# Normed attention rebuilt on row groups: four heads' scores in four PSUM banks

## The diff under test

K and Q weights are centred once, at the start, so the projections come out centred and the centring of each element goes. The per-head weight and bias move from GpSimd to the scale and bias of ScalarE's copies out of PSUM, after the transpose; these copies write the keys twice, once with the even heads' columns of each pair scaled and the odd ones zero, once the reverse (`parity`). A head's scores are then a matmul of 32 rows, and four of them go to four row groups and four PSUM banks, which each round uses again; the values go to four column groups. `sm`, `p`, `den` have four buffers in place of two. The projections' banks are shared: `mix` takes x transposed, V and the output; `kq` takes K and Q and their transposes; one `tr` bank in place of two. Stages of an element are spread over more elements: x, K, Q, squares and the power are two elements ahead, normalising and transposing two rounds behind the scores, the values three, the output two elements behind.

```diff
-    pe.wait_ge(*kd_done.at(n, r // 2 + 1))
-    pe.wait_ge(*mx_done.at(n, 4 * r - 4))
-    pe.matmul(sc[r % 2][0:S, 0:4 * S], qT[:, u, r // 2, :], kd[:, u, 4 * r:4 * r + 4, :],
-              start=True, stop=True).then_inc(sc_done.sem, 1)
+    pe.wait_ge(*mx_done.at(n, 4 * r))
+    for j in range(4):
+        rows = slice(32 * j, 32 * j + 32)
+        pe.matmul(sc[j][0:S, 0:S], qT[rows, u, r // 2, :], kz[rows, u, r // 2, r % 2, :],
+                  start=True, stop=True).then_inc(sc_done.sem, 1)
...
-    mm = pe.matmul(ov[32 * (g % 4):32 * (g % 4) + 32, (g // 4) * S:(g // 4 + 1) * S],
-                   vm[:, u, h, :], pT[:, r % 2, j * S:(j + 1) * S], start=(j % 2 == 0), stop=(j % 2 == 1))
+    mm = pe.matmul(ov[32 * j:32 * j + 32, half_heads * S:(half_heads + 1) * S],
+                   vm[:, u, 8 * half_heads + 2 * j + e, :], pT[:, r % 2, j * S:(j + 1) * S],
+                   start=(e == 0), stop=(e == 1))
...
     def squares(m, u):
+        act.activation(c[:, u, :], kq[0:S, :], ACT.Copy)
+        act.activation(sq[:, :], kq[0:S, :], ACT.Square).then_inc(sq_done.sem, 1)
...
     def copy_kq(m, u):
+        for e in range(2):
+            act.activation(kz[:, u, :, e, :], kq[:, 0:KD * S].rearrange("p (k s) -> p k s", s=S), ACT.Identity,
+                           bias=kb[:, e:e + 1], scale=kw[:, e:e + 1])
+        act.activation(qT[:, u, :, :].rearrange("p k s -> p (k s)"), kq[:, KD * S:2 * KD * S], ACT.Identity,
+                       bias=lns[:, 3:4], scale=lns[:, 2:3]).then_inc(qk_done.sem, 1)
...
     def maxima(m, u, r):
+        dve.wait_ge(*exp_done.at(n, 4 * r - 12))
         for j in range(4):
+            stand(dve, turns, *sc_done.at(n, 4 * r + j + 1))
+            dve.tensor_tensor_reduce(sm[:, r, j, :], sc[j][0:S, 0:S], cm[:, :], -1 / 4, 3e38, ALU.add, ALU.min,
+                                     nb[:, r, j:j + 1]).then_inc(mx_done.sem, 1)
...
+    # GpSimd: affine() and part_heads() are gone
+    def sequence(m, u):
+        if there(m, u, 2):
+            root(*shift(m, u, 2))
+        if there(m, u, -2):
+            norm(*shift(m, u, -2))
...
+    # TensorE
+    def sequence(m, u):
+        for r in range(4):
+            if there(m, u, (r + 1) // 4) and r < 3:
+                scores(*lag(m, u, r, -1))
+            if r == 2 and there(m, u, 1):
+                turn_kq(*shift(m, u, 1), ahead=there(m, u, 2))
+            if there(m, u, (r - 2) // 4):
+                turn(*lag(m, u, r, 2))
+            if there(m, u, (r - 3) // 4):
+                values(*lag(m, u, r, 3))
+            if r == 0 and there(m, u, 2):
+                turn_x(*shift(m, u, 2))
+            if r == 1 and there(m, u, 2):
+                project_kq(*shift(m, u, 2))
+            if r == 1 and there(m, u, -2):
+                project_out(*shift(m, u, -2))
+            if r == 3 and there(m, u, 1):
+                scores(*shift(m, u, 1), 0)
+                project_v(*shift(m, u, 1), ahead=there(m, u, 2))
```

More of the change, by code:

```diff
@@ L1301, in normed_attention @@
         wkq = a.sb("wkq", [P, KD, 2 * D])
+        wsum = a.sb("wsum", [P, KD * HH])
         wv = a.sb("wv", [P, KD, D])
         wu = a.sb("wu", [P, KD, D])
-        lw = a.sb("lw", [P, 2 * D])
-        lb = a.sb("lb", [P, 2 * D])
+        lns = a.sb("lns", [P, 4])
+        par = a.sb("par", [P, 2])
+        kw = a.sb("kw", [P, 2])
+        kb = a.sb("kb", [P, 2])
         cm = a.sb("cm", [S, S])
-        hm = a.sb("hm", [P, HC])
         ident = a.sb("ident", [P, P])
@@ L1311, in normed_attention @@
         xr = a.sb("xr", [S, 2, D])
-        xT = a.sb("xT", [P, KD * S])
-        total = a.sb("total", [S, HH])
-        mean = a.sb("mean", [S, HH])
+        xT = a.sb("xT", [P, 2, KD * S])
         c = a.sb("c", [S, 2, 2 * D])
         sq = a.sb("sq", [S, 2 * D])
-        total2 = a.sb("total2", [S, HH])
+        total = a.sb("total", [S, HH])
         rs = a.sb("rs", [S, HH])
-        kT = a.sb("kT", [P, KD, S])
+        kz = a.sb("kz", [P, 2, KD, 2, S])
         qT = a.sb("qT", [P, 2, KD, S])
-        kd = a.sb("kd", [P, 2, H, S])
         vm = a.sb("vm", [S, 2, H, 2 * HD])
[L1323 to L1327, removed]
+        sm = a.sb("sm", [S, 4, 4, S])
+        nb = a.sb("nb", [S, 4, 4])
+        p = a.sb("p", [S, 4, 4, S])
+        den = a.sb("den", [S, 4, 4])
+        rec = a.sb("rec", [S, 4, 4])
         pT = a.sb("pT", [S, 2, 4 * S])
@@ L1335, in normed_attention @@
         xn = a.sb("xn", [S, 2, D])
-        proj = [a.psum(f"proj{n}") for n in range(2)]
-        sc = [a.psum(f"sc{n}") for n in range(2)]
-        tr = [a.psum(f"tr{n}") for n in range(2)]
+        mix = a.psum("mix")
+        kq = a.psum("kq")
+        sc = [a.psum(f"sc{j}") for j in range(4)]
+        tr = a.psum("tr")
         ov = a.psum("ov")
-        yo = a.psum("yo")
         turns = a.sem("turns")
@@ L1344, in normed_attention @@
         setup = a.sem("setup")
+        centred = a.sem("centred")
         xq_in = [Event(a, f"xq_in{n}", 1, unit=16) for n in range(2)]
@@ L1347, in normed_attention @@
         stored = [Event(a, f"stored{n}", 1, unit=16) for n in range(2)]
-        proj_done = Event(a, "proj_done", 4, 8)
+        xt_done = Event(a, "xt_done", 1, 1)
         xT_done = Event(a, "xT_done", 1)
+        kq_done = Event(a, "kq_done", 1)
+        sq_done = Event(a, "sq_done", 1)
         sum_done = Event(a, "sum_done", 1)
[L1351 to L1355, removed]
-        cn_done = Event(a, "cn_done", 1)
[L1357 to L1363, removed]
+        rs_done = Event(a, "rs_done", 2, 1)
+        cn_done = Event(a, "cn_done", 1)
+        kqT_done = Event(a, "kqT_done", 1)
+        qk_done = Event(a, "qk_done", 1, 1)
+        pv_done = Event(a, "pv_done", 1)
+        v_done = Event(a, "v_done", 1, 1)
+        sc_done = Event(a, "sc_done", H)
+        mx_done = Event(a, "mx_done", H)
+        exp_done = Event(a, "exp_done", H, 12)
         rec_done = Event(a, "rec_done", 4)
         pn_done = Event(a, "pn_done", 4)
-        tr_done = Event(a, "tr_done", 4, 1)
+        tr_done = Event(a, "tr_done", 4, 3)
         ca_done = Event(a, "ca_done", 2)
@@ L1371, in normed_attention @@
         yo_done = Event(a, "yo_done", 1, 1)
-        z_done = Event(a, "z_done", 1, 1)
+        z_done = Event(a, "z_done", 1, 2)
         st_done = Event(a, "st_done", 1)
@@ L1376, in normed_attention, with shift, there, lag @@
         pool_step = a.sem("pool_step")
-        LOADS = 7
+        LOADS = 6
+        CENTRED = 5
         x_s = x.rearrange("(b s) d -> b s d", s=S)
         out_s = out.rearrange("(b s) d -> b s d", s=S)
-        def prev(m, u):
-            return (m, 0) if u else (m - 1, 1)
+        def shift(m, u, d):
+            return m + (u + d) // 2, (u + d) % 2
+        def there(m, u, d):
+            return not isinstance(m, int) or 0 <= 2 * m + u + d < B
+        def lag(m, u, r, steps):
+            return (*shift(m, u, (r - steps) // 4), (r - steps) % 4)
         def passes(eng, body):
-            body(0, 0, behind=False)
-            body(0, 1)
+            for n in range(-2, 2):
+                body(n // 2, n % 2)
             with eng.Fori(1, B // 2 - 1) as m:
@@ L1392, in passes @@
                 body(m, 1)
-            body(B // 2 - 1, 0, beyond=False)
-            body(B // 2 - 1, 1, ahead=False, beyond=False)
-            body(B // 2, 0, here=False, ahead=False, beyond=False)
+            for n in range(B - 2, B + 2):
+                body(n // 2, n % 2)
         block = ctx.enter_context(nc.Block())
@@ L1411, in load @@
                 n = 2 * m + u
[L1413 removed]
+                sp.wait_ge(*xt_done.at(n, -1))
                 sp.dma_start(xq[:, u, :], x_s[n]).then_inc(xq_in[u].sem, 16)
@@ L1424, in store, with body @@
                 sp.dma_start(out_s[n], xn[:, u, :]).then_inc(stored[u].sem, 16)
[L1426 to L1441, removed]
+            def body(m, u):
+                if there(m, u, 4):
+                    load(*shift(m, u, 4))
+                if there(m, u, -3):
+                    store(*shift(m, u, -3))
+                if there(m, u, 0):
+                    load_residual(m, u)
+            for n in range(-4, 4):
+                body(n // 2, n % 2)
+            with sp.Fori(2, B // 2 - 2) as m:
+                body(m, 0)
+                body(m, 1)
+            for n in range(B - 4, B + 3):
+                body(n // 2, n % 2)
             for u in range(2):
@@ L1446, in _ @@
         def _(pool):
-            open_all(pool, rs_done, ln_done, kd_done, xn_done)
+            open_all(pool, rs_done, xn_done)
             identity(pool, ident, setup, 0)
@@ L1451, in _ @@
             pool.wait_ge(setup, 4)
-            pool.wait_ge(w_in, 16 * LOADS)
             def root(m, u):
                 n = 2 * m + u
-                stand(pool, turns, *sum2_done.at(n, 1))
-                pool.tensor_scalar(rs[:, :], total2[:, :], 1 / HD, LN_EPS, ALU.mult, ALU.add).then_inc(rs_done.sem, 1)
+                pool.wait_ge(*cn_done.at(n, 0))
```

(180 more changed lines are left out.)

75 lines of the change are left out of this document (28 added, 47 removed).

## The program it belongs to

```python
def _ln(v, w, b):                       # over the 16 values of a head
    mu = jnp.mean(v, axis=-1, keepdims=True)
    var = jnp.mean(jnp.square(v - mu), axis=-1, keepdims=True)
    return (v - mu) * jax.lax.rsqrt(var + LN_EPS) * w + b
k = _ln((x @ Wk.T).reshape(b, t, 16, 16), kln_w, kln_b)
q = _ln((x @ Wq.T).reshape(b, t, 16, 16), qln_w, qln_b)
v = (x @ Wv.T).reshape(b, t, 16, 16)
dot = jnp.einsum('bqhs,bkhs->bhqk', q, k) / 4
attn = jax.nn.softmax(jnp.where(causal, -jnp.inf, dot), axis=-1)
out = jnp.einsum('bhqk,bkhs->bqhs', attn, v).reshape(b, t, e) @ Wu.T
x = _layernorm(x + out)
```

## The kernel as it stood

| | |
|---|---|
| median of 3 runs | 4432.09 us |
| the profiled execution's own time | 4428.92 us |
| its span | 4427.2 us |
| granted TensorE clock, mean of the span | 0.842 |
| exponentials of this stage, first to last start | 1660.0 to 2326.5 us |
| elements in the stage | 32 |
| busy in the whole span | PE 75%, VectorE 53%, ScalarE 49%, GpSimd 37% |

### Profiler output for the unedited kernel

The page is one execution under the profiler, slowest core; times in us unless marked ns, Lnnn a source line. Parts: engine busy times, 40 slices in busy tenths (PEclk is TensorE's granted clock), DMA queues, the critical chain, the costliest instruction groups (busy, mean ns, idle before and its releaser), DMA issues. The chain is left out here.

```text
span 4427.2 us, 82278 instructions
## 1 busy us (share of the span) xinstructions
PE 3325.3 (75%) x20398; PEld 2048.2 (46%) x20398; DVE 2349.4 (53%) x10450; ACT 2156.2 (49%) x6589; POOL 1639.2 (37%) x2356
## 2 busy tenths in 40 slices
PE   7999897889888336677775877777777776687772
PEld 5566655666666223333332444444444443444441
DVE  1222222666666755555555888888888884311112
ACT  3433342666665104444443777777777774221110
POOL 1111112555554356665652444444444442010004
PEclk9999997999999767777776778878778786799996
DMA  1000001111110010000001000000000001315673
GB/s 58 18 11 13 16 12 38 40 37 33 37 38 30 25 62 10 17 14 14 14 14 35 18 16 18 17 15 19 17 15 17 19 13 47 139 34 165 219 229 115
DMA packets 112025, 189.93 MB, mean 43 GB/s; under 512 B 11038, under 2 KB 95774, under 8 KB 105694
## 3 DMA queue, kind: packets, MB, share of 16 engines
q1 hardware_dynamic: 102238, 166.84, 12.1%
q10 hardware_dynamic: 7200, 14.68, 0.8%
q0 software_dynamic: 2400, 6.56, 0.4%
HBM read 150.43 MB, written 37.62 MB: 42 GB/s over the span
## 5 line engine op out<-in xcount | busy, mean ns | idle before, releaser
L3067 DVE MAX8 sa_cand<-sa_s 128x8 f32<-128x45 f32 (+3 forms) x3328 | 406.5, 194 | 35.8 <-ACT sa_s L2913 32.2
L672 POOL TENSOR_SCALAR ca_p<-ca_p,ca_rec 100x361 f32<-100x361 f32 x512 | 286.8, 579 | 343.8 <-DVE ca_rec L950 343.3
L2796 PE MATMUL sa_tr<-sa_ident,sa_s 128*128 128x128 f32 (+3 forms) x1248 | 282.7, 346 | 172.8 <-POOL sa_s L2672 108.3
L852 ACT ACTIVATE ca_p<-ca_sm,ca_nb 100x361 f32<-100x361 f32 x512 | 301.9, 591 | 211.0 <-DVE ca_nb L936 210.0
L2672 POOL TENSOR_SCALAR sa_s<-sa_s,sa_unit,sa_nu 128x361 f32<-128x361 f32 (+1 forms) x416 | 261.3, 644 | 308.7 <-DVE sa_nu L3158 308.7
L2796 PEld LDWEIGHTS sa_tr<-sa_ident,sa_s 128*128 128x128 f32 (+3 forms) x1248 | 189.4, 182 | 274.9 <-issue 265.0
L2921 ACT ACTIVATE sa_s<-sa_s,sa_nt 128x361 f32<-128x361 f32 (+1 forms) x416 | 243.9, 590 | 131.7 <-DVE sa_nt L3119 131.7
L1635 ACT ACTIVATE na_p<-na_sm,na_nb 100x100 f32<-100x100 f32 x512 | 187.2, 366 | 232.8 <-DVE na_nb L1714 228.3
L936 DVE CUSTOM_DVE_ANT_0 ca_sm<-ca_sc,ca_mb 100x361 f32<-100x361 f32 x512 | 252.4, 527 | 69.3 <-PE ca_sc L759 56.4
L2663 POOL TENSOR_TENSOR sa_over<-sa_cand,sa_tc 128x384 f32<-128x384 f32 (+1 forms) x128 | 113.1, 883 | 475.7 <-DVE sa_tc L3086 270.9
L2929 ACT ACTIVATE sa_spare_a<-sa_s,sa_nu 128x361 bf16<-128x361 f32 (+1 forms) x416 | 247.7, 597 | 53.5 <-DVE sa_nu L3160 53.4
(11 more groups left out here) (323 smaller groups left out, 8177.0 us busy)
## 6 DMA issues: line engine op xcount, KB each, us to landing
ea_we<-m_experts SPq DMA_DIRECT2D x40, 1024.0 KB, 6.5
ea_wd<-m_experts SPq DMA_DIRECT2D x40, 512.0 KB
ca_cTs<-cT SPq DMA_DIRECT2D x32, 361.0 KB
sa_cTs<-cT SPq DMA_DIRECT2D x32, 361.0 KB
rows_in<-me_zeros ACTq DMA_DIRECT2D x1, 7168.0 KB
ea_xe<-rows_in SPq DMA_DIRECT2D x40, 128.0 KB
rows_out<-ea_ye ACTq DMA_DIRECT2D x40, 128.0 KB
ca_ms<-mask SPq DMA_DIRECT2D x32, 141.0 KB
```

What stands on the lines that cost most here:

```text
L672: ins = pool.tensor_scalar(p[:, r, j, :], p[:, r, j, :], rec[:, r, j:j + 1], 1.0, ALU.mult, ALU.mult)
L852: act.activation(p[:, r, j, :], sm[:, r % 2, j, :], ACT.Exp, bias=nb[:, r % 2, j:j + 1], scale=-1.0, accum_out=den[:, r, j:j + 1]).then_in ...
L2796: mm = pe.transpose(tr[f % 2][0:kn, c0:c0 + rows], s[0:rows, u, i, k0:k0 + kn], ident[0:rows, 0:rows])
L3067: ins = dve.max(cand[0:rows, i, q, :], s[0:rows, u, i, PART[q]:PART[q + 1]])
```

## Expected

A chain through GpSimd was taken to set the 20.8 us period; afterwards PE's 11.6 us at some 82% busy gives 14.1. Saving 6.7 us on 32 batches, 214 us, with setup and pipeline ends cancelling, gives 4218 us (4160 to 4290).

## On the chip

The edit saved 4.6% of the run time.

The kernel after took 4226.24 us (median of 4 runs, 4217.98 to 4229.34) against 4431.82 us before (4418.12 to 4438.46); the ratio of the times is 0.9537, 95% interval 0.9511 to 0.9563. PE stands for TensorE.

The account below looks back on a forecast made before the run.

Parts of the forecast that it names:

- The score round waits for a chain through GpSimd, and that chain sets the period.: Normed-attention stage before: the first 4-head score round waits for a chain through GpSimd, which sets the 20.8 us period.
- Power, affine and key passes are all inside the loop.: GpSimd before: power 5.46 us, two affine passes about 1.3 each, two block-diagonal key passes 1.52 each, all inside the batch-to-batch loop.
- The change starts the power two elements ahead.: GpSimd's power in normed attention: the change starts it two batches ahead; no separate saving given.
- The period falls to the busiest engine, 11.6 us of PE at 82% busy, 14.1 us.: Stage after: period falls to what the busiest engine needs, PE's 11.6 us at some 82% busy, giving 14.1 us.
- That saves 6.7 us: Stage period per batch: 6.7 us saved, on 32 batches 214 us.
- Four row groups take the scores to about 2 us.: PE's score matmuls: four row groups should take them from 4.6 us a batch to about 2.
- If the rounds ran as one serial loop, 4458 us.: Rival: single score-bank set makes rounds serial, about 5.4 us each, period 21.6 us, 4458 us; no separate chance, slower 0.04.
- A milder form, PE held at its lower clock by gaps, leaves some 16 us, 4280 us.: Milder rival: gaps hold PE at its lower clock, period some 16 us, 4280 us; no separate chance given.

## Review

### Why the time came out as forecast

**The main cause.** In the kernel before, one element's chain of power, scale, weight and bias, transposes, the next element's K/Q projection, centring, squares, sums and the next power closed on itself once per element, and its length was the period, 21.1 us in the mean of the stage. The change shortens this loop and opens it: K and Q of the next element are projected ahead of this element's transposes, so the chain may take more than one period, and the period falls to 14.55 us. With only the projection, squares and sums moved back to the old place, in the kernel after, the time was 4354.77 us: 129 of the 206 us gone. Leaving the weight and bias passes out of the old order gave 93 us, but putting them back into the new order cost nothing (4221.68 us). So the order settles what those passes cost.

The parts do not add up. In the old order weight, bias and centring left out together gave 124 us (4304.69 us), and the change lies 78 us below that. The kernel after with its projection moved back is 50 us slower than that run, though it has these passes out as well: its projections took 3.0 to 3.7 us of PE (TensorE) in mid-stage, in place of 1.96, and stand behind the next element's scores. So the 129 us hold more than the loop that closes again. The kernel before with the new order alone was not run, and what the order is worth there stays open.

**"The score round waits for a chain through GpSimd, and that chain sets the period."** Right: leaving two GpSimd passes of 2.6 us an element out of the kernel before took 2.7 us off its period (21.13 to 18.39), though GpSimd was waiting 5.5 us an element.

**"Power, affine and key passes are all inside the loop."** Wrong for the key passes, the largest of the listed savings at 3.0 us an element. Left out of the kernel before, they changed nothing: 4430.86 us against 4428.70, ratio 1.0001 (0.9987 to 1.0014). They ran while GpSimd had to wait for the next sums anyway. The error did not enter the forecast time, which was worked out from PE's work. In their place stand centring (31 us, measured in the old order) and the order itself.

**"The change starts the power two elements ahead."** The kernel before did that too: both versions take the power of the element after next. What moved is where the projection stands: before the next element's transposes, in the second round in place of the fourth. That step, worth up to 129 us in the new kernel, is not in the forecast.

**"The period falls to the busiest engine, 11.6 us of PE at 82% busy, 14.1 us."** The sizes were close: per element (a 60 us window scaled to 14.55 us) PE took 11.6 us, VectorE 10.0, ScalarE 9.8, GpSimd 7.8, against forecasts of 11.6, 9.8, 9.7 and about 8; the period was 14.55 and the share 80%. But the reason does not hold as stated. With the row groups taken away, PE's work on scores went from 2.2 to 4.7 us an element (43.7 us for 20.25 elements, 93.0 for 20) and the time stayed (4220.23 us, ratio to before 0.9523 against 0.9537, intervals overlapping). So a sum of PE's work over a fixed busy share does not give the period; the 82% was an assumption that landed well. PE's speed still counts. In mid-stage after the change, 18 of 26 elements ran the K/Q projection in 1.96 us and took 13.94 us in the mean; in 8 it took 2.9 to 3.6 us, at the lower clock, and the element 16.52 us. An element of each kind:

```profile
1970.91 5.46 POOL L1457 TENSOR_TENSOR na_rs<-na_rs,na_half 100x32 f32<-100x32 f32 x1
...
1981.44 3.59 PE L1496 MATMUL na_kq<-na_wkq,na_xT 128*100 128x512 f32 x4
...
1987.54 5.46 POOL L1457 TENSOR_TENSOR na_rs<-na_rs,na_half 100x32 f32<-100x32 f32 x1
...
1996.77 1.96 PE L1496 MATMUL na_kq<-na_wkq,na_xT 128*100 128x512 f32 x4
...
2001.17 5.46 POOL L1457 TENSOR_TENSOR na_rs<-na_rs,na_half 100x32 f32<-100x32 f32 x1
```

The powers lie 16.63 us apart with the slow projection and 13.63 with the fast one. After the change the waits stand at PE for VectorE's normalised rows (2.9 us an element) and at ScalarE for V and for K/Q (2.6 and 2.1), so it is a ring of the three engines rather than one of them; which wait ends last in it stays open.

**"That saves 6.7 us" an element, from 20.8 to 14.1.** Both ends were too low, and the difference came out right by luck. The forecast took its window of 332.8 us for 16 periods; the 16 powers that start in it lie 21.34 us apart. After the change the period in mid-stage was 14.73 us. The difference is 6.6 us an element.

**"Four row groups take the scores to about 2 us."** Right in size, 2.1 us, and worth nothing in the time of the kernel (4220.23 us without them). In elements that ran the projection at the higher clock they were worth about 1.1 us: 13.94 us an element against 15.03 with full rows, where all of 26 elements ran the projection in 1.96 us. The 8 elements of 16.52 us, which only the kernel with row groups has, took most of that back; this is read from one profiled execution of each. The Trainium skill's TensorEngine Tiling (Array Packing) page, section Overview, gives up to 4x for a contraction of 32 rows or fewer. Here PE's busy time on scores was 2.1 times smaller than with full rows (93.0 us against 43.7 in 300 us).

**"If the rounds ran as one serial loop, 4458 us."** The single set of four score banks did not do this: VectorE's wait for scores fell from 5.3 to 0.9 us an element, and the period was 14.55 us where this case needed 21.6.

**"A milder form, PE held at its lower clock by gaps, leaves some 16 us, 4280 us."** This came true in part: 8 of 26 elements in mid-stage ran the projection at the lower clock and took 16.52 us. That is close to the forecast's 16 us, but for these elements alone. What let the clock fall in them was not tried.

### What to carry to other kernels

When every engine is idle a good part of the time, write down the chain that leads from one iteration's instruction to the same instruction of the next, and add it up; if the sum is the period, look for time on that chain first. Here two passes on it, 2.6 us an element, cost 93 us (2.9 us an element) though their engine waited, and two longer passes beside it cost nothing. Look for the place where an engine's fixed order, or a shared buffer, makes the next iteration's first step wait for this iteration's last: moving that step ahead opens the loop, and here the two passes on it then cost nothing. When less work on an engine does not show in the time, compare the iterations one by one at the same clock before calling the work free.

### What the runs showed of the hardware

**PE's clock pays work back.** In the kernel after, the granted clock in the stage was 0.80, and 0.84 when the same schedule had more than twice the score work; it was 0.64 when the projection waited in the loop and PE stood 38.2 + 27.7 us of 300 before scores and transposes. Within the kernel after, the four K/Q projection matmuls of one element took 3.59 us and those of the next 1.96 us (the 1.2 and 2.4 GHz levels). So here a PE with less work, or more waiting, ran at a lower clock, and part of the work saved on it was lost again: the 8 slow elements of 26 took 2.6 us more than the others.

**VectorE's normalising pass and GpSimd's passes meet.** The pass over 100x400 took 729 ns in the mean before, 575 after, and 782 when the two GpSimd passes were put back; in the kernel before, one that ran beside GpSimd's bias pass took 1.58 us. This is what the Trainium skill's SBUF — State Buffer page, section Who interferes with whom, says of a VectorE instruction with two SBUF inputs against a GpSimd instruction that reads SBUF. None of it showed in the time of the new order: 4221.68 us with the slower passes, 4226.24 without. Groups of the kernel after with the passes put back, 1900 to 2062 us:

```profile
L1719 DVE TENSOR_TENSOR na_p<-na_p,na_rec 100x400 f32<-100x400 f32 x45 | 35.2, 782 | 1.5
...
L1459 POOL TENSOR_TENSOR na_c<-na_c,na_lw 100x512 f32<-100x512 f32 x11 | 14.0, 1271 | 9.5 <-DVE na_c L1697 9.5
```

**A power is long on GpSimd for its size**: 5.46 us for 100 x 32 values in every run here.
